# First pair of each self-attention: who clears the semaphores of the block before it, and constant products around the first scores

**Profiler page.** The page is one execution under the profiler, slowest core; times in us unless marked ns, Lnnn a source line. Parts: engine busy times, 40 slices in busy tenths (PEclk is TensorE's granted clock), DMA queues, the critical chain, the costliest instruction groups (busy, mean ns, idle before and its releaser), DMA issues. The chain is left out here.

```text
span 4279.0 us, 78952 instructions
## 1 busy us (share of the span) xinstructions
PE 3767.8 (88%) x29399; PEld 2352.0 (55%) x29399; DVE 2280.2 (53%) x4828; ACT 1844.5 (43%) x2793; POOL 1364.9 (32%) x869
## 2 busy tenths in 40 slices
PE   6998986779879999896898999999999978888788
PEld 2675765335457777453554455555555555554444
DVE  3778785622355555223996455554555355454633
ACT  4665653234444443345231234444444346555522
POOL 0554541000020000000663466767767622111200
PEclk7999996889989999898999999999999989999899
DMA  2222220011003322110000000000000000000076
GB/s 54 61 71 60 65 60 6 0 35 67 17 24 87 87 84 69 55 54 14 1 1 13 17 17 22 16 16 22 16 16 21 1 16 1 8 8 5 1 191 168
DMA packets 51608, 165.50 MB, mean 39 GB/s; under 512 B 18842, under 2 KB 20701, under 8 KB 51341
## 3 DMA queue, kind: packets, MB, share of 16 engines
q1 hardware_dynamic: 51469, 163.69, 13.8%
HBM read 162.41 MB, written 1.22 MB: 38 GB/s over the span
## 5 line engine op out<-in xcount | busy, mean ns | idle before, releaser
L1302 DVE TENSOR_REDUCE max_parts<-ps 112x3 f32<-112x1500 f32 x256 | 440.7, 1721 | 503.8 <-PE ps L1128 503.8
L1071 POOL TENSOR_TENSOR added_probs<-added_probs,probs_t 125x1792 f32<-125x1792 f32 x128 | 509.4, 3980 | 54.2 <-ACT probs_t L1279 44.6
L1279 ACT ACTIVATE probs_t<-ps 125x1792 f32<-125x1792 f32 x192 | 319.4, 1664 | 471.7 <-PE ps L1154 471.7
L1128 PE MATMUL ps<-keys_t,q_masked 32*112 32x500 f32 x1536 | 279.3, 617 | 42.5 <-DVE max_parts L1302 30.5
L1151 PE MATMUL ps<-q_masked,keys_t 32*125 32x224 f32 x3072 | 297.6, 369 | 1.9 <-ACT probs_t L1279 0.4
L1797 ACT ACTIVATE hidden<-ps,expert_w 128x448 f32<-128x448 f32 x272 | 172.2, 633 | 240.0 <-PE ps L1768 216.8
L2688 POOL TENSOR_SCALAR scores<-scores,top 112x1500 f32<-112x1500 f32 x32 | 178.0, 5563 | 305.6 <-DVEq L2913 305.6
L2428 POOL TENSOR_TENSOR faded<-state,work 128x256 f32<-128x256 f32 x112 | 125.7, 1123 | 446.4 <-DVE state L2530 352.9
L1154 PE MATMUL ps<-neg_max_rows,ones 1*125 1x224 f32 x3072 | 260.9, 349 | 0.0
L1768 PE MATMUL ps<-x_norm,expert_w 128*128 128x448 f32 x544 | 220.2, 549 | 16.1 <-DMA expert_w<-in_L0f_e 8.1
L1151 PEld LDWEIGHTS ps<-q_masked,keys_t 32*125 32x125 f32 x3072 | 171.5, 181 | 96.1 <-issue 51.4
(11 more groups left out here) (482 smaller groups left out, 7668.0 us busy)
## 6 DMA issues: line engine op xcount, KB each, us to landing
ctx_t<-in_ctx_t SPq DMA_DIRECT2D x64, 562.5 KB, 4.3
ctx_cols<-in_ctx_t SPq DMA_DIRECT2D x64, 562.5 KB, 4.4
ctx_r<-in_ctx_r SPq DMA_DIRECT2D x64, 509.2 KB
ctx_rows<-in_ctx_r SPq DMA_DIRECT2D x32, 509.2 KB
gate_rows<-gates_l SPq DMA_DIRECT2D x16, 896.0 KB, 5.4
expert_w<-in_L0f_e SPq DMA_DIRECT2D x9, 514.5 KB, 3.7
expert_w<-in_L1f_e SPq DMA_DIRECT2D x8, 514.5 KB, 3.6
ctx_r<-in_ctx_r SPq DMA_DIRECT2D x64, 59.1 KB
```

Of the source, the lines that this page charges most:

```text
L1071: pool.tensor_tensor(added[:, :, :, :], before, pt[:, u % 3], ALU.add).then_inc(units_added, 1)
L1128: mm = pe.matmul(k.bank(MAX_BANK + i % 3, 0, K3, p1=R), qm[group(g), par, at:at + R], kt[group(g), par, c * K3:(c + 1) * K3], start=True, ...
L1279: act.activation(pt[:, u % 3], score_banks(), ACT.Exp).then_inc(exp_done, 1)
L1302: dve.tensor_reduce(parts[:, par, 3 * w:3 * w + 3], k.ps[0:R, MAX_BANK:MAX_BANK + 3, 0:K3], AX.X, ALU.max).then_inc(tops_read, 1)
```

**Starting point.**

| what | value |
|---|---|
| median of three runs | 4281.46 us |
| the profiled execution | 4280.82 us, span 4279.0 us |
| PE busy | 3767.8 us (88%), 29399 instructions |
| DVE busy | 2280.2 us (53%) |
| ACT busy | 1844.5 us (43%) |
| POOL busy | 1364.9 us (32%), 869 instructions |
| granted TensorE clock, mean | 0.938 |

**Task.**

```python
x = ...                      # (32, 56, 128), kept as 128 x 1792 on chip
def _L2_ffn_ref(x, ...):     # four encoder layers as experts, gates by sequence
    def _encoder_layer(x, iw, ib, ow, ob, ...):
        qkv = x @ iw.T + ib
        scores = jnp.einsum('bhqd,bhkd->bhqk', q, k) / scale
        attn = jax.nn.softmax(scores, axis=-1)
        o = jnp.einsum('bhqk,bhkd->bhqd', attn, v).transpose(0, 2, 1, 3).reshape(b, s, d)
        o = o @ ow.T + ob
        x = _layernorm(x + o, n1w, n1b)
        ff = jax.nn.relu(x @ l1w.T + l1b) @ l2w.T + l2b
        return _layernorm(x + ff, n2w, n2b)
    ...
def _L3_attn_ref(x, wq, wk, wv, wproj, g_rms):
    q, k = (rms(q), rms(k))
    q, k = (rope(q), rope(k))
    scores = jnp.einsum('bhtd,bhsd->bhts', qh, kh) * scale + 1.0
    attn = jax.nn.softmax(scores, axis=-1)
    y = jnp.einsum('bhts,bhsd->bhtd', attn, vh)
```

**Modification.** After three kinds of block the semaphores are cleared by the SP engine (SyncE) where GpSimd did it: the projection of queries and keys, the block behind an encoder's attention, and the two blocks of the rotary embedding. In the self-attentions without a causal mask PE also runs products of the identity with the first 448 columns of the queries, into a PSUM bank that is overwritten later: two before it waits for the first scores' inputs, three after the first scores, one before the first turning of probabilities.

```diff
--- before.py
+++ after.py
@@ -85,7 +85,7 @@
 
 
 @contextmanager
-def signals(nc, *names, settle=False):
+def signals(nc, *names, settle=False, clear_by=None):
 
     st = ExitStack()
     turn = "_b" if WAITING and WAITING[-1][1] == "" else ""
@@ -99,7 +99,7 @@
                     pool.sem_clear(s)
     else:
         for s in sems:
-            nc.gpsimd.sem_clear(s)
+            (clear_by or nc.gpsimd).sem_clear(s)
     while WAITING:
         WAITING.pop()[0].close()
     if settle:
@@ -460,9 +460,9 @@
                                            vs[:, par, a, c].rearrange("p h d -> p (h d)"), start=True, stop=True)
                     mm.then_inc(o_ready, 1)
 
-                def keep_clock(times):
+                def keep_clock(times, bank=0):
                     for _ in range(times):
-                        pe.matmul(k.bank(0), k.ident[:, :], qf[:, 0:CH], start=True, stop=True)
+                        pe.matmul(k.bank(bank), k.ident[:, :], qf[:, 0:CH], start=True, stop=True)
 
                 def turn_out(n, par):
                     pe.wait_ge(o_moved, n + 1)
@@ -474,12 +474,18 @@
                         scores(n + 1, 1 - par)
                     if since(n, 2):
                         turn_out(n - 2, par)
+                    if not since(n, 1) and causal is None:
+                        keep_clock(1, T_BANK)
                     turn_probs(n, par)
                     values(n, par)
                     if since(n, 1):
                         sums(n - 1, 1 - par)
+                if causal is None:
+                    keep_clock(2, T_BANK)
                 pe.wait_ge(gap_set, 2)
                 scores(0, 0)
+                if causal is None:
+                    keep_clock(3, T_BANK)
                 if first:
                     pe.wait_ge(zeroed, 2)
                 over_pairs(pe, body, NP)
@@ -617,7 +623,7 @@
 def qk_projection(k, wq, wk, src, q, kk, scale, bq=None, bk=None):
 
     nc = k.nc
-    with signals(nc, "q_ready", "k_ready", "moved") as (q_ready, k_ready, moved), nc.Block() as block:
+    with signals(nc, "q_ready", "k_ready", "moved", clear_by=nc.sync) as (q_ready, k_ready, moved), nc.Block() as block:
         @block.tensor
         def _(pe):
             project(pe, k, 0, wq, src, q_ready)
@@ -1964,7 +1970,7 @@
     names = ("loaded", "out_ready", "out_added", "centred1", "squared1", "var_ready1", "logged1", "rstd_ready1", "normed1",
              "up_ready", "hidden_ready", "down_ready", "down_added", "centred2", "squared2", "var_ready2", "logged2",
              "rstd_ready2", "normed2", "q_ready", "q_moved", "k_ready", "k_moved", "own_v")
-    with signals(nc, *names) as (loaded, out_ready, out_added, centred1, squared1, var_ready1, logged1, rstd_ready1, normed1,
+    with signals(nc, *names, clear_by=nc.sync) as (loaded, out_ready, out_added, centred1, squared1, var_ready1, logged1, rstd_ready1, normed1,
                                  up_ready, hidden_ready, down_ready, down_added, centred2, squared2, var_ready2, logged2,
                                  rstd_ready2, normed2, q_ready, q_moved, k_ready, k_moved, own_v), nc.Block() as block:
 
@@ -2215,7 +2221,7 @@
         sq = k.w[4]
         for t, scale in ((q, HD ** -0.5), (kk, 1.0)):
             names = ("squared", "ms_ready", "logged", "rms_ready", "normed", "rot_ready", "own_s")
-            with signals(nc, *names) as (squared, ms_ready, logged, rms_ready, normed, rot_ready, own_s), \
+            with signals(nc, *names, clear_by=nc.sync) as (squared, ms_ready, logged, rms_ready, normed, rot_ready, own_s), \
                     nc.Block() as block:
                 @block.tensor
                 def _(pe):
```

**Effect.** About level: a run takes 0.31% less time than it did.

The changed kernel takes 4268.41 us (median of seven runs, 4259.57 to 4275.13) against 4281.46 us of the kernel before (here the median of seven runs too, 4278.89 to 4286.93), which is 13.05 us less. The ratio is 0.9969, with a 95% interval of 0.9957 to 0.9980. That is faster than forecast, and outside the range. In a second comparison, with more runs of both, the medians were 4267.98 and 4278.71 us: 10.7 us less, ratio 0.9976 (0.9965 to 0.9988). That gain lies inside the 2 to 12 us that the range allowed, the 13.05 us of the first comparison just outside.

The account below looks back on a forecast made before the run. Self-attention starts were taken as bound by a chain over engines, not one engine's throughput. Three experts gain 7 us together, the first about 0.9, layer 3 0, causal at most 0.2: 8 us, less 1, giving 4274.5 us, range 4269.5 to 4279.5.

Parts of the forecast that it names:

- GpSimd stages 1.49 us late because it clears 24 semaphores, and moving this to SP takes it off: Start of self-attention: PE's scores wait for GpSimd's staging, 1.49 us behind VectorE's entry; clearing by SP removes this at three experts.
- Each of these microseconds reaches the end, 4.5 us at three experts: Self-attention starts are bound by a chain over engines, so the 1.49 us comes off at each of three experts.
- The products are worth 0.9 us net at each of four experts, and nothing behind the start: Expert attention starts: 0.7 us of delays against gains of 0.4 (scores), 0.8 (turning) and 0.4 (values), about 0.9 net.
- The sum of the terms is 8 us, and 1 us comes off for places where the clock falls nevertheless: Whole kernel: three experts together 7 us, the first about 0.9, layer 3 0, causal 0.2 at most; 1 us deducted.
- The two leading products end 0.3 us after the scores could begin, and the last one delays the first turning by 0.4: Expert attention starts at full clock: the added products' cost, together 0.7 us; three further products fit the shift's 2.5 us.
- In layer 3 it evens out, since two products take 2.8 us at half clock and the earlier rise of the clock pays for them: Layer 3's attention start: first scores delayed over 1 us, roughly paid back by the earlier clock rise, net 0.
- If the clock fell nevertheless, the kernel would end near 4284 us: Rival: idle ahead of products lowers the clock; five blocks each lose some 2 us net. Slower by over 0.2%: chance 0.04.

**Why the prediction was wrong.**

The prediction said 4274.5 us, 7 us less than before, by 2.3 us at each of three experts, 0.9 at the first, nothing in layer 3, less 1 us of caution. Measured were 13.05 us less, and 10.7 in a second comparison with more runs. **The main cause of the gain is that the added products keep TensorE's clock at 2.4 GHz through the start of the encoder experts' attentions**: alone they shortened the stage that the change touches by 7.4 us (638.81 to 631.40), the clears by SP alone by 1.8 us, and both together by 10.7 us (to 628.07). The stage runs from the last sum of layer 2's cross-attention to the sum behind layer 3's attention; its times before and with both are means of two traces, the others stand on one trace each. Starts are told below by the time from VectorE's fill of 128x144, with which an attention begins, to PE's scores of the fourth pair ("fourth scores").

- *GpSimd stages 1.49 us late because it clears 24 semaphores, and moving this to SP takes it off.* Right as a mechanism: staging came 1.70 us earlier against VectorE's fill, and so did the first scores with the clears alone (1.11 us after the fill against 2.81).
- *Each of these microseconds reaches the end, 4.5 us at three experts.* Not by itself. With the clears alone the three later experts had gained 0.3, 2.0 and 0.4 us by the fourth scores, layer 3 lost 2.2 us, and the stage gained 1.8 us. The clock had fallen at these starts, and at the second expert it stayed at 1.2 GHz for about nine microseconds where it had been about seven, so that more of the work ran at half clock (a second turning of 1.86 us where 1.04 stood). On top of the products the same clears brought the fourth scores of the three experts forward by 1.3, 1.6 and 1.3 us, near the forecast, and the stage by 631.40 - 628.07 = 3.3 us.
- *The products are worth 0.9 us net at each of four experts, and nothing behind the start.* This is the term that failed: some 3.6 us in all, where the products alone gave 7.4, of which 5.3 by the fourth scores. At the starts of the three later experts they gave 1.0 to 1.2 us, near the forecast (12.78, 13.10 and 12.78 us against 13.81, 14.18 and 13.94, the means before). At the first expert it was 0.9 us against one trace of before and 3.1 against the other, where the slow stretch lasted past the fourth scores; the forecast had read one expert in one trace. And it put at nothing the slow clock between the fourth scores and the first weighted sum of an expert (VectorE adding the first part of its output to the residual): in the mean of the two traces before it cost 3.3 us, mostly in dips of the clock of 1.7 us each early in the block behind an attention, and with the products alone there was none. Dips late in that block took 1.0 us of this back: 1.9 us in all with the products alone, 1.9 in one trace of before and none in the other.
- *The sum of the terms is 8 us, and 1 us comes off for places where the clock falls nevertheless.* With both parts the starts of the four experts gave 8.7 and 10.4 us against the two traces of before (later experts 11.47 us against 13.75 to 14.29, 2.3 to 2.8 us each), 9.5 in the mean. The way from the fourth scores to the first weighted sums gave 1.6 more, the late dips 0.2, and the rest of the stage lost 0.6: 10.7 us. So the sum was 1.5 us low at the starts and had nothing for the 1.2 us behind them, and the 1 us taken off had no such place at the starts. Further 2.3 us of the 13.05 lie outside the stage.
- *The two leading products end 0.3 us after the scores could begin, and the last one delays the first turning by 0.4.* About right: the first scores came at 1.49 us after the fill with them and at 1.11 without, 0.38 us later, and the first turning began 1.53 us behind the start of the exponential with the last product and 1.08 us without the products. With only the two leading products left out, the clock fell behind the 3.06 us that PE then had no work, and the stage was 6.0 us longer, 4.6 of it by the fourth scores. The four other products, on top of the clears alone, gave 3.0 us.
- *In layer 3 it evens out, since two products take 2.8 us at half clock and the earlier rise of the clock pays for them.* The sum was right, one size in it was not. There the clock is down before the block begins; the leading products took 3.32 us and put the first scores off from 0.85 to 2.25 us after the fill. The 2.8 us came from eight matmuls in the kernel before that were read as running at half clock, while the granted clock over the last 3.41 us of their 5.64 was 0.62. From fill to sum it took 68.60 us against 68.42; without the leading two it took 67.58.
- *If the clock fell nevertheless, the kernel would end near 4284 us.* This did not come about: PE's pause ahead of the leading products was 1.2 to 1.8 us, and the clock held in every later expert of four traces (two of the change, one with a block added ahead, one with the products alone). Its own terms, 2 us at each of five blocks, would also give some 4291 us and not 4284.

The Trainium skill, in "TensorE: Matmul & The Clock Gate", Part 1 on the clock gate, says that the throttled state is the default "and activity releases the throttle", and that how long a kernel runs slow differs from run to run, with where its work falls. The traces agree with both: with the clears alone the low clock lasted about nine microseconds from the second expert's start, in the kernel before about seven, and both times it rose while PE was busy throughout; and the two traces of the kernel before have their dips in different places while their stages differ by 0.34 us.

Open: of the 13.05 us of the first comparison, 2.3 lie outside the stage, and no trace accounts for them. They are within what medians move by here: the kernel before had medians of 4281.46, 4278.71 and 4279.84 us in three comparisons, and in the second comparison nothing is left over (10.7 us against 10.7 in the stage). Nor is it shown that the products are what keeps the dips behind the attentions away. These dips lie some 70 us behind the added products, and they come and go between two traces of one kernel. With the block added ahead of the first expert, which moved the experts by 2 us, no early one turned up and two late ones did; with the two leading products left out an early one lay behind the fourth expert.

**What to carry to other kernels.**

Where a chain over several engines starts anew while TensorE's clock is up, a few constant products in PE's idle time, placed so that PE's pauses stay short (1.2 to 1.8 us held here, 3.06 us did not), can be worth more than taking a microsecond out of the chain. An earlier start into a falling clock gave most of its gain back at two of three later experts here, and in layer 3 more than all. Where the clock is already down and the pause is behind, leading products delay the work (layer 3: fourth scores at 12.94 us with them, 11.93 without). Price such a change by the pitch of several pairs in more than one trace, not by the first pair in one, and add up the parts of the stage: its total can come out as expected while a late dip and a missing early one cancel.

**What the runs showed of the hardware.**

- GpSimd's clears cost 0.071 us each: taking away 24, 7 and 3 of them moved staging against VectorE's fill by 1.70, 0.50 and 0.21 us. SP is hardly faster: behind the last expert its 24 clears moved its first DMA issue from 0.56 to 1.93 us after VectorE's last work, 0.057 us each, with no one waiting.
- The clock can dip while PE is busy throughout, behind a pause of only 1.86 us (eight matmuls at 3653.94 us in the kernel before took 4.97 us and not 3.27), and on another run of the same kernel it doesn't dip there.
- Clears alone plus products alone, 1.8 and 7.4 us, make 9.2 us; together they gave 10.7. Most of the difference is layer 3, where the clears alone lost 2.2 us from fill to sum (70.65 against 68.44) and with the products they lost nothing (68.60 with and without the clears).
